# Weights and C spread by DMA, and a residual stream summed in PSUM, in a two-layer scan and expert kernel

## The chip, the cores and the metric

The kernel runs as one program on all 8 cores of a Trainium2 chip. Cores 2b and 2b+1 share batch b; nothing is exchanged between cores. The time of a run is that of the slowest core, in device microseconds (us). Each core has TensorE (PE), VectorE (DVE), ScalarE (ACT), GpSimd (POOL) and SyncE (SP), which only issues DMAs (ScalarE issues one more, a part of the context).

## What is computed

```python
x = x + tanh(g_xattn[0]) * xattn0(ctx, layernorm(x))   # state space scan gated by silu(z), z = layernorm(x)
x = x + tanh(g_ffn[0])   * ffn0(layernorm(x))          # 14 experts of 176, top 2, and a shared one of 352
x = x + tanh(g_xattn[1]) * xattn1(ctx, layernorm(x))
x = x + tanh(g_ffn[1])   * ffn1(layernorm(x))          # 16 experts of 128, top 2, and a shared one of 256
# xattn: u = silu(conv(in_proj(ctx)));  dt_lo, B, C = x_proj(u);  delta = softplus(dt_proj(dt_lo))
#        state = state * exp(delta * A) + (delta * u) * B;  y = sum_n state * C + D * u;  y * silu(z)
# ffn:   sum over experts e of combine[t, e] * down_e(silu(gate_e(x)) * up_e(x)), plus the shared expert
```

x is 4 x 256 tokens x 256 channels, the context 4 x 256 x 128, and the scan has 16 states. Every expert is computed for every token; `combine` is zero where it isn't one of the two chosen.

## The kernel before, in words

A core computes layer 0 for all 256 tokens of its batch, and layer 1 for its own 128 tokens. `order()` writes one list of steps by hand, and each engine walks through it and takes the steps that are its own, so this list is the order of the instructions on each engine. SP's order is written apart. Engines wait for each other by semaphores.

**First scans.** The 16 states go as 8 units of two. For unit g, TensorE spreads the two rows of B (`brep`) and of C (`crep`) over 128 partitions by a matmul with a column of `sel`; ScalarE makes the decays into PSUM (`decay`) and copies C to `c_now` (`ccopy`); VectorE multiplies and scans (`bmul`, `scan`); GpSimd multiplies with C (`cmul`, line 645; of the last unit VectorE does half); TensorE adds the units up in `ps_out[0]` by matmuls with the identity (`add_up`). There are five places for states, two for decays and two for C.

**Between.** The sum is gated by silu of the normed x (`gate`), turned by TensorE (`turn_y`), added to x in SBUF by VectorE, normed (`renorm`: statistics, the root by GpSimd at line 747, the scaling at 1344), turned again (`turn_x`) and copied to `xn_next`. The router's scores follow, a chain of small VectorE operations (`scores`, `softmax`, `rank`), which ends in `cw3`, the weight of every expert for every token. TensorE turns it (line 1237). ScalarE, VectorE and GpSimd split it into three bf16 parts (`cw_t`, `cw_rest`, lines 1003 to 1005, 1703 and 803).

**Experts of layer 0.** The hidden width is cut in 11 pieces j of 256, each in two halves: 22 steps k. In step k TensorE makes gate and up of step k (`gate_up`, 1172), ScalarE the tanh (995), VectorE the silu and the product (1694, 1603), and then the hidden rows are multiplied by the weight of their expert (`weigh`: GpSimd at 723, VectorE for steps 19 to 21). Steps 0 and 1 are the shared expert and need no weight. The weight is spread to hidden rows by a TensorE matmul with the 0/1 table `expert` (`cw_rep`, 1247) into `ps_t`, and copied to SBUF by ScalarE (`cw_copy`, line 1010, shown as line 816). The down matmul of step k - 3 (1213) stands behind gate and up of step k on TensorE. Beside this run the scans of layer 1 in half units on VectorE (1648, 1653) with `brep` and `crep` (1059) on TensorE and the products with C on GpSimd (768, 776); and layer 1's weights are split in a high part by ScalarE (`hi`) and a low one by GpSimd (`lo`, 715).

**Border to layer 1.** VectorE adds the experts to x (1431), makes statistics, picks the core's own tokens by the 0/1 scalars `keep` (1438, 1474), gates (1417); TensorE turns (1103) and the same norm follows. In waits TensorE multiplies an idle tile (`keep_warm`, 1043). Layer 1's experts (1187, 1229) close the program.

**SP** issues 9 small loads, six gate and up pieces of layer 0 (`raw(0, j)`, 512 KB each), 11 `down(0, j)`, `expert` (704 KB), and six `raw(1, j)`; then it waits until places of the first stage are free (the last of it is the split of B of layer 1), issues the other eight `raw`, and then each `down(1, j)` when its place is free. Tiles of the first stage lie in the places of the later weights.

## Time and profile before

| | |
|---|---|
| median of 3 runs (from, to) | 154.06 us (153.50, 154.12) |
| the profiled execution: own time | 153.74 us |
| its slowest core: span | 151.8 us |
| spans of the 8 cores | 150.9 to 151.8 us |
| busy: PE, DVE, ACT, POOL | 134.3, 123.2, 88.5, 93.7 us |

The span is the time from the first to the last instruction of a core; the run's own time is 1.94 us longer. The stages of the slowest core by the trace: first loads and projections to 18 us, scans of layer 0 to 47 us, gate, norm and the first gate and up to 55 us, router to 62 us, steps of layer 0's experts to 115.7 us, border to 127.5 us, layer 1's experts to 149.7 us.

Busy time of an engine counts its instructions and says nothing of whether anything waited for them. A row of the timeline gives the start and the summed duration of merged instructions; matmuls overlap, so what one costs is read from the start of one row to the start of the next. A matmul of fp32 stands as two entries in the trace and as one in the program's order.

### The profile page before, as it was taken

The page shows a single profiled execution, that of the slowest core. Times are in us where ns is not written, and L with a number is a line of the kernel's source. Part 1 is how long each engine was busy: PE and PEld are TensorE (multiplying, and loading weights), DVE is VectorE, ACT ScalarE, POOL GpSimd, SP SyncE. Part 2 cuts the span into 40 slices and gives each one's busy share as a digit, 9 for nine tenths or more (in the row PEclk, how much of TensorE's full clock was granted, in tenths as well). Part 3 has the DMA queues.
Part 4 walks back from the last instruction along what each step waited for, and adds up shares of the span by engine and source line. Part 5 has one row for each costly group of instructions (what it writes and reads, how often), then busy time and mean ns, then how long its engine had stood idle before and what let it go on. Part 6 is the DMA issues. An engine that isn't in the chain of part 4 may idle for free.

```text
span 151.6 us, 2391 instructions; the slowest of 8 cores (150.9 to 151.8 us)
## 1 busy us (share of the span) xinstructions
PE 134.3 (89%) x663; PEld 96.3 (64%) x663; DVE 123.2 (81%) x278; ACT 88.5 (58%) x202; POOL 93.7 (62%) x87
## 2 busy tenths in 40 slices
PE   6986575998797599989999999999999988999992
PEld 1452332453243398758887888888999535888892
DVE  0598999999998799998989889889845882868652
ACT  3269999969690122665947666684743322694540
POOL 4003357767682730285799998899899801099950
PEclk9996555599999999999999999999999999999999
DMA  5789999999500009998201102202202000000001
GB/s 140 146 267 349 315 244 319 318 318 385 211 8 0 0 13 275 268 305 321 70 18 54 69 6 69 69 0 69 69 4 69 0 0 2 4 0 0 2 0 35
DMA packets 7500, 18.23 MB, mean 120 GB/s; under 512 B 1088, under 2 KB 1856, under 8 KB 7488
## 3 DMA queue, kind: packets, MB, share of 16 engines
q1 hardware_dynamic: 7344, 17.96, 38.4%
q10 hardware_dynamic: 144, 0.13, 0.3%
q8 instruction: 5, 0.08, 0.2%
q14 instruction: 7, 0.06, 0.1%
HBM read 17.96 MB, written 0.13 MB: 119 GB/s over the span
## 4 chain that ended last, share of the span: by engine, by line
PE 60%; DVE 14%; ACT 10%; issue 7%; DMA 4%; POOL 3%; SPq 1%; DVEq 0%; ACTq 0%; POOLq 0%
PE ps_gu L1172 20%; PE ps_out L1213 9%; PE ps_gu L1187 7%; PE ps_out L1229 4%; PE ps_out L1087 4%; DMA ctx_t<-ctx_in 4%; ACT ps_decay L917 2%; PE ps_b L1043 2%; PE ps_b L1187 2%; PE ps_t L1247 2%; POOL wide_hl L715 2%; DVE state L1628 1%; DVE state L1641 1%; PE ps_b L1059 1%; PE ps_out L1070 1%
## 5 line engine op out<-in xcount | busy, mean ns | idle before, releaser
L1172 PE MATMUL ps_gu<-xn_next,wide_raw 128*128 128x256 f32 (+1 forms) x224 | 42.6, 338 | 0.5 <-ACT xn_next L816 0.5
L1172 PEld LDWEIGHTS ps_gu<-xn_next,wide_raw 128*128 128x128 f32 x224 | 35.0, 191 | 3.7 <-ACT xn_next L816 0.7
L995 ACT ACTIVATE th<-ps_gu 128x256 f32<-128x256 f32 x29 | 11.1, 384 | 26.9 <-PE ps_gu L1172 22.2
L715 POOL TENSOR_TENSOR wide_hl<-wide_raw,wide_hl 128x1024 fp32r<-128x1024 f32 x9 | 21.3, 2371 | 3.8 <-ACT wide_hl L816 3.0
L645 POOL TENSOR_TENSOR state<-state,c_now 128x1024 f32<-128x1024 f32 (+1 forms) x9 | 17.9, 1994 | 7.7 <-DVE state L1641 7.7
L1213 PE MATMUL ps_out<-down_w,hid 128*128 128x256 f32 x88 | 22.5, 384 | 0.0
L1653 DVE TENSOR_TENSOR_SCAN state<-ps_x,state 128x512 f32<-128x512 f32 x16 | 19.6, 1223 | 0.5
L1694 DVE SCALAR_TENSOR_TENSOR th<-th,ps_gu 128x256 f32<-128x256 f32 x29 | 12.1, 417 | 7.1 <-ACT th L995 6.9
L1213 PEld LDWEIGHTS ps_out<-down_w,hid 128*128 128x128 f32 x88 | 15.2, 190 | 2.1 <-issue 0.2
L1641 DVE TENSOR_TENSOR_SCAN state<-ps_decay,state 128x1024 f32<-128x1024 f32 x7 | 15.9, 2278 | 0.0
L733 POOL TENSOR_TENSOR down_lo<-down_w,down_hi 128x512 fp32r<-128x512 f32 x9 | 11.4, 1295 | 7.0 <-DVE cw L1588 7.0
L902 ACT ACTIVATE ps_x<-delta,a_neg 128x255 f32<-128x255 f32 x32 | 14.0, 474 | 0.9 <-DVE state L1653 0.8
L723 POOL TENSOR_TENSOR hid<-hid,z_normed 128x256 f32<-128x256 f32 x17 | 12.2, 729 | 2.8 <-ACT z_normed L816 2.0
L917 ACT ACTIVATE ps_decay<-delta,a_neg 128x255 f32<-128x255 f32 x32 | 13.3, 469 | 0.5 <-DVE state L1641 0.5
L1087 PE MATMUL ps_out<-state,const 128*128 128x512 f32 x24 | 12.1, 628 | 0.5 <-POOL state L645 0.5
L1648 DVE TENSOR_TENSOR state<-du,ps_b 128x512 f32<-128x512 f32 x16 | 10.8, 676 | 0.0
L816 ACT ACTIVATE wide_hl<-wide_raw 128x1024 fp32r<-128x1024 f32 x9 | 9.5, 1052 | 0.0
L776 POOL TENSOR_TENSOR acc<-acc,state 128x512 f32<-128x512 f32 x7 | 8.9, 1271 | 0.5
L1603 DVE TENSOR_TENSOR hid<-ps_gu,th 128x256 f32<-128x256 f32 x20 | 8.5, 424 | 0.7
L768 POOL TENSOR_TENSOR state<-state,c_now 128x512 f32<-128x512 f32 x7 | 8.9, 1272 | 0.0
L1187 PE MATMUL ps_gu<-wide_hl,xn_hi 128*128 128x512 f32 x28 | 7.9, 404 | 0.5 <-issue 0.5
L1087 PEld LDWEIGHTS ps_out<-state,const 128*128 128x128 f32 x24 | 4.6, 209 | 5.7 <-issue 4.3
(208 smaller groups left out, 247.1 us busy)
## 6 DMA issues: line engine op xcount, KB each, us to landing
wide_raw<-wide_in SPq DMA_DIRECT2D x20, 512.0 KB, 11.4
down_w<-down_in SPq DMA_DIRECT2D x20, 256.0 KB, 13.1
expert<-expert_in SPq DMA_DIRECT2D x1, 704.0 KB, 14.0
pack<-pack_in SPq DMA_DIRECT2D x2, 273.0 KB, 7.1
conv_w<-conv_in SPq DMA_DIRECT2D x2, 133.0 KB, 3.9
...
```

The costliest lines, as they stand in the source:

```text
L645: return ops.tensor_tensor(states, states, c.broadcast_to([P, halves.stop - halves.start, 2, L]), ALU.mult)
L715: nc.gpsimd.tensor_tensor(wide_hl[:, j, 0], wide_raw[:, j, 0], wide_hl[:, j, 1].bitcast(F32), ALU.subtract).then_inc(wide_lo_done, 1)
L723: nc.gpsimd.tensor_tensor(hid[:, i % HID_PLACES], hid[:, i % HID_PLACES], cw_now[:, n % 2], ALU.mult).then_inc(hid_by_pool, 1)
L902: ins = nc.scalar.activation(ps_x[:, i * L + 1:(i + 1) * L], delta[:, 1, h, 1:L], ACT.Exp, scale=a_neg[:, 1, n:n + 1])
L917: ins = nc.scalar.activation(ps_decay[g % 2][:, o + 1:o + L], delta[:, 0, h, 1:L], ACT.Exp, scale=a_neg[:, 0, n:n + 1])
L1087: mm = pe.matmul(ps_out[0][:], ident, unit(g)[:, :, i], start=False, stop=False)
L1172: mm = pe.matmul(gu_bank(arg)[:, out_cols], wide_raw[:, j, 1, first:first + P], xn_next[:, d, tokens], start=(d == 0), stop=(d == NH - 1))
L1187: mm = pe.matmul(gu_bank(arg)[:], xn, w, start=(i == 0), stop=(i == len(prods) - 1))
L1213: mm = pe.matmul(ps_out[tile][:, 0:D], hid[:, arg % HID_PLACES, at:at + P], down_w[:, j, blk * D:(blk + 1) * D], start=(j == blk == 0), st ...
L1641: nc.vector.tensor_tensor_scan(s, a[:], s, 0.0, ALU.mult, ALU.add).then_inc(scan_done, 1)
L1653: nc.vector.tensor_tensor_scan(s, ps_x[:], s, 0.0, ALU.mult, ALU.add).then_inc(scan_done, 1)
L1694: nc.vector.scalar_tensor_tensor(out=th[:, arg % HIDS], in0=th[:, arg % HIDS], scalar=1.0, in1=gu_bank(arg)[:, 0:PIECE], op0=ALU.add, op1= ...
```

## The change

1. **Weights of layer 0's experts.** `cw_rep`, `cw_copy`, the three-part split and the table `expert` go. The turned weights (a matmul with `gate_diag`, which also multiplies by tanh(g_ffn)) are copied to a 16-row fp32 tile, stored to a DRAM tensor `cw_far`, and spread from there by SP's DMAs, a row repeated over the hidden rows of its expert, 39 DMAs for steps 2 to 21, into four places. For steps 18 to 21 ScalarE copies them on to PSUM (`cw_place`) and VectorE multiplies (one step more than before).
2. **C of layer 1.** It is stored to a DRAM tensor `c_far` and spread in two DMAs of 512 KB, to `c_more` and, after the first scans, to `c_now`. Layer 1's `crep` and `ccopy` go.
3. **SP's order.** `raw(1, 0)` and `raw(1, 1)` go ahead of the downs; the store and the two spreads of C stand ahead of the eight late loads, which no longer wait for the split of B; the `down(1, j)` are issued among the weight spreads.
4. **Splits.** Splits 0 and 1 go into the first scans, behind `cmul` 1 and 3, the high part in places that are free; splits 2 to 5 to steps 6, 9, 12 and 15, split 6 to step 19. `D * u` of layer 1 is made by GpSimd ahead of the first `cmul`.
5. **Residual stream in PSUM.** x is put into `ps_x` and `ps_t` by identity matmuls (`inject`) ahead of the last sum, and the turned y is added on top. x goes into `ps_out` likewise before the down matmuls, and the own tokens are picked by matmuls with `keep_diag`. Statistics read PSUM, ScalarE copies x back (`x_kept`), and VectorE's additions and picks at 1479, 1431, 1438 and 1474 go. At the border 29 idle matmuls become 10, behind the first gate 5 become 2.
6. **Smaller moves.** z's norm and tanh go from unit 4 to unit 7 of the scans; in the last unit only one pair is added by VectorE (before, both).

TensorE where the first scans end, before (`ps_out<-state` sums, then the gate's turn, the idle matmuls, the turn of the normed x, and gate and up of the first step):

```order
L1082 MATMUL ps_out<-state,const 128x256 x4
L1075 MATMUL ps_out<-state,const 128x256 x2
L1103 MATMUL ps_x<-const,gated 128x128 x2
L1103 MATMUL ps_t<-const,gated 128x128 x2
L1043 MATMUL ps_gu<-idle 128x512 x5
L1103 MATMUL ps_x<-const,normed 128x128 x2
L1172 MATMUL ps_gu<-xn_next,wide_raw 128x128 x4
```

and after:

```order
L1150 MATMUL ps_out<-state,const 128x256 x4
L1196 MATMUL ps_x<-x,const 128x256
L1196 MATMUL ps_t<-x,const 128x256
L1142 MATMUL ps_out<-state,const 128x256 x2
L1144 MATMUL ps_out<-state,const 128x256
L1221 MATMUL ps_x<-const,gated 128x128 x2
L1221 MATMUL ps_t<-const,gated 128x128 x2
L1230 MATMUL ps_out<-x,const 128x256 x2
L1110 MATMUL ps_gu<-idle 128x512 x2
L1161 MATMUL ps_x<-const,normed 128x128 x2
L1257 MATMUL ps_gu<-xn_next,wide_raw 128x128 x4
```

Two matmuls of x stand ahead of the last sum, the sum has one matmul more, and two more stand with two idle ones ahead of the turn of the normed x.

TensorE in two steps of layer 0's experts, before (`ps_t<-cw_t,expert` is `cw_rep`, `ps_b<-bstack,sel` `brep`, `ps_t<-bstack,sel` `crep`):

```order
L1059 MATMUL ps_b<-bstack,sel 128x256 x2
L1247 MATMUL ps_t<-cw_t,expert 128x256
L1213 MATMUL ps_out<-down_w,hid 128x256 x2
L1059 MATMUL ps_t<-bstack,sel 128x128 x2
L1172 MATMUL ps_gu<-xn_next,wide_raw 128x256 x4
L1247 MATMUL ps_t<-cw_t,expert 128x256
L1213 MATMUL ps_out<-down_w,hid 128x256 x2
L1172 MATMUL ps_gu<-xn_next,wide_raw 128x256 x4
```

and after:

```order
L1126 MATMUL ps_b<-bstack,sel 128x256 x2
L1298 MATMUL ps_out<-down_w,hid 128x256 x2
L1257 MATMUL ps_gu<-xn_next,wide_raw 128x256 x4
L1298 MATMUL ps_out<-down_w,hid 128x256 x2
L1257 MATMUL ps_gu<-xn_next,wide_raw 128x256 x4
```

Per two steps two `cw_rep` and one `crep` are gone; nothing is added.

SP behind the first 26 loads, before (all that it issues until the end):

```order
L653 DMA expert<-expert_in 128x2816
L653 DMA wide_raw<-wide_in 128x1024 x14
L653 DMA down_w<-down_in 128x512 x9
```

and after, up to the weights of step 3:

```order
L682 DMA wide_raw<-wide_in 128x1024 x4
L711 DMA c_far<-rest 16x128
L714 DMA c_more<-c_far 128x1024
L717 DMA c_now<-c_far 128x1024
L682 DMA wide_raw<-wide_in 128x1024 x8
L734 DMA cw_far<-cw_t 16x256
L744 DMA z_normed<-cw_far 96x256
L744 DMA z_normed<-cw_far 32x256
L744 DMA z_normed<-cw_far 128x256
```

The store of the weights and all spreads stand in the same queue behind the eight late loads.

The diff, cut to its core:

```diff
-SPLIT_AT = (3, 6, 9, 12, 15, 18)
+SPLIT_AT = {2: 6, 3: 9, 4: 12, 5: 15}
+EARLY_SPLIT_AT = {1: 0, 3: 1}
+HIGH_PLACES = {0: 9, 1: 10}
-BY_VECTOR = (19, 20, 21)
+BY_VECTOR = (18, 19, 20, 21)
+CW_PLACES = 4
...
         def cw_out(m):
             if m is not None:
-                o.append(("cw_rep", m))
-                if m in BY_POOL:
-                    o.extend([("cw_copy", m), ("weigh", m)])
+                o.append(("weigh" if m in BY_POOL else "cw_place", m))
...
+            sp.wait_ge(proj_copied, 2)
+            sp.dma_start(c_far, rest[2 * GRP + NS:3 * GRP, 1, OWN:L]).then_inc(c_stored, 16)
+            sp.wait_ge(c_stored, 16)
+            for n, place in enumerate((c_more, c_now)):
+                if n:
+                    wait_weighted(sp, LAST_UNIT)
+                half = c_far[n * NQ:(n + 1) * NQ].rearrange("n l -> (n l)").unsqueeze(0).broadcast_to([P, NQ * OWN])
+                sp.dma_start(place[:].rearrange("p a b -> p (a b)"), half).then_inc(c_s[n], 16)
             sp.wait_ge(u_ready, 2 * NH)
             sp.wait_ge(dt_psum, 2)
-            sp.wait_ge(b_split, 2)
             sp.wait_ge(a_exp, 2)
             sp.wait_ge(skip_ready, 2)
             for j in range(EARLY_PLACES, NP[0]):
                 raw(0, j)
...
+            sp.wait_ge(cw_turned, 1)
+            sp.dma_start(cw_far, cw_t[:]).then_inc(cw_stored, 16)
+            sp.wait_ge(cw_stored, 16)
+            for i in range(UNWEIGHED[-1] + 1, FIRST[1]):
+                if i % 2 and i >= 7:
+                    down_next((i - 7) // 2)
+                before = i - CW_PLACES
+                if before in BY_POOL:
+                    sp.wait_ge(hid_by_pool, BY_POOL.index(before) + 1)
+                for rows, cols, e, tokens in cw_parts(i):
+                    weights = cw_far[e:e + 1, tokens].broadcast_to([rows.stop - rows.start, tokens.stop - tokens.start])
+                    sp.dma_start(cw_now[cw_place(i)][rows, cols], weights).then_inc(cw_s[cw_place(i)], 16)
...
@@ pool
             def lo(j):
-                if j == LAST_SPLIT:
-                    pool.wait_ge(acc_whole, 1)
...
             def weigh_hidden(i):
                 pool.wait_ge(hid_done, i + 1)
-                pool.wait_ge(cw_copied, n + 1)
+                pool.wait_ge(cw_s[cw_place(i)], cw_spread(i))
...
@@ scalar
+                elif what == "keep":
+                    for t in range(TOKENS[arg]):
+                        act.wait_ge(stat_done, X_NORM[arg] + t + 1)
+                        copy(x_own[:] if arg else x[:, t], turn_bank(t)[:, 0:D]).then_inc(x_kept, 1)
                 elif what == "own":
+                    for t in range(NH):
+                        act.wait_ge(stat_done, Z_NORM[1] + t + 1)
+                        copy(x[:, t], ps_out[t][:, 0:D]).then_inc(x_kept, 1)
...
@@ tensor
+                elif what == "inject":
+                    pe.wait_ge(x_s, 16)
+                    pe.wait_ge(dbu_done, NQ)
+                    pe.wait_ge(scan_done, NQ)
+                    for t in range(NH):
+                        pe.matmul(turn_bank(t)[:, 0:D], ident, x[:, t], start=True, stop=False)
+                elif what == "own":
+                    pe.wait_ge(diag_set, 1)
+                    for t in range(NH):
+                        pe.wait_ge(x_kept, NH + t + 1)
+                        for half in range(NH):
+                            mm = pe.matmul(pick_bank(t), keep_diag[:, half], x[:, t, half * OWN:(half + 1) * OWN],
+                                           start=(half == 0), stop=(half == 1))
+                        mm.then_inc(z_picked, 1)
+                        pe.matmul(turn_bank(0)[:, 0:D], keep_diag[:, t], x[:, t], start=(t == 0), stop=False)
+                    keep_warm(ps_b, 2)
...
+                elif what == "keep":
+                    if arg == 0:
+                        pe.wait_ge(c_copied, NQ)
+                        for t in range(NH):
+                            pe.wait_ge(x_kept, t + 1)
+                            pe.matmul(ps_out[t][:, 0:D], ident, x[:, t], start=True, stop=False)
+                        keep_warm(ps_gu[0], 2)
...
@@ vector
-            def add_ffn(t):
+            def z_stats(t):
                 dve.wait_ge(down_done, FFN.index((0, NP[0] - 1, t)) + 1)
-                nc.vector.scalar_tensor_tensor(out=x[:, t], in0=ps_out[t][:, 0:D], scalar=gate_f[:, 2:3], in1=x[:, t],
-                                               op0=ALU.mult, op1=ALU.add).then_inc(x_added, 1)
+                stats(Z_NORM[1] + t, ps_out[t][:, 0:D])
+                moments(Z_NORM[1] + t)
...
             def renorm(y):
                 for t in ts:
                     dve.wait_ge(y_psum, NH * y + t + 1)
-                    nc.vector.tensor_tensor(running(y, t), running(y, t), turn_bank(t)[:, 0:D],
-                                            ALU.add).then_inc(x_gated, 1)
-                    stats(X_NORM[y] + t, running(y, t))
+                    stats(X_NORM[y] + t, turn_bank(t)[:, 0:D])
```

## Rows read from the trace of the kernel before

**Rows 1.** Page: granted TensorE clock in 40 slices, tenths of full speed.
```profile
PEclk9996555599999999999999999999999999999999
```

**Rows 2.** Stretches: length, each engine's busy us (count), clock, DMA share, GB/s.
```profile
80.00:100.00 20.00, 20.00 (x106) 16.58 (x105) 18.27 (x29) 13.54 (x34) 18.66 (x18) 1.00 0.16 50
```

**Rows 3.** Timeline of TensorE over two steps: start, us, engine, line, operation.
```profile
84.46 1.89 PE L1172 MATMUL ps_gu<-xn_next,wide_raw 128*128 128x256 f32 x8
...
86.41 0.27 PE L1247 MATMUL ps_t<-cw_t,expert 128*128 128x256 bf16 x1
86.51 1.03 PE L1213 MATMUL ps_out<-down_w,hid 128*128 128x256 f32 x4
87.38 0.28 PE L1059 MATMUL ps_t<-bstack,sel 128*128 128x128 bf16 x2
87.49 1.95 PE L1172 MATMUL ps_gu<-xn_next,wide_raw 128*128 128x256 f32 x8
...
90.25 0.38 PE L1172 MATMUL ps_gu<-xn_next,wide_raw 128*128 128x256 f32 x1
```

**Rows 4.** Groups by shape, 66 to 116 us: busy, mean ns, idle before.
```profile
L715 POOL TENSOR_TENSOR wide_hl<-wide_raw,wide_hl 128x1024 fp32r<-128x1024 f32 x6 | 14.2, 2365 | 3.0 <-ACT wide_hl L816 3.0
L723 POOL TENSOR_TENSOR hid<-hid,z_normed 128x256 f32<-128x256 f32 x17 | 12.3, 732 | 2.7 <-ACT z_normed L816 2.6
L816 ACT ACTIVATE wide_hl<-wide_raw 128x1024 fp32r<-128x1024 f32 x5 | 5.2, 1049 | 0.0
```

**Rows 5.** Timeline of the first scans, 26 to 31 us.
```profile
26.55 1.67 ACT L917 ACTIVATE ps_decay<-delta,a_neg 128x255 f32<-128x255 f32 x4
...
29.25 2.36 POOL L645 TENSOR_TENSOR state<-state,c_now 128x1024 f32<-128x1024 f32 x1 [0.95 <-DVE state L1641]
30.33 2.28 DVE L1641 TENSOR_TENSOR_SCAN state<-ps_decay,state 128x1024 f32<-128x1024 f32 x1
```

**Rows 6.** Timeline where the first scans end, 46 to 52 us.
```profile
46.74 1.37 PE L1075 MATMUL ps_out<-state,const 128*128 128x256 f32 x4 [0.38 <-DVE state L1389]
48.26 0.88 DVE L1411 SCALAR_TENSOR_TENSOR gated<-ps_out,gate_f,z_silu 128x256 f32<-128x256 f32 x2 [0.30 <-PE ps_out L1075]
49.28 0.42 DVE L1479 TENSOR_TENSOR x<-x,ps_x 128x256 f32<-128x256 f32 x1
51.77 0.44 PE L1103 MATMUL ps_x<-const,normed 128*128 128x128 f32 x2 [1.07 <-DVE normed L1344]
```

**Rows 7.** Timeline from the turned weights to the first weighed down matmul.
```profile
62.03 0.38 ACT L816 ACTIVATE cw_t<-ps_t 128x256 bf16<-128x256 f32 x1 [0.51 <-PE ps_t L1237]
...
66.11 1.97 PE L1172 MATMUL ps_gu<-xn_next,wide_raw 128*128 128x256 f32 x8
...
68.63 1.10 PE L1213 MATMUL ps_out<-down_w,hid 128*128 128x256 f32 x4
```

**Rows 8.** Timeline of SP's queue, issues of the eight late loads.
```profile
54.88 4.82 SPq L653 DMA_DIRECT2D wide_raw<-wide_in  x8
```

**Rows 9.** Stretches: length, granted clock, DMA share, GB/s.
```profile
57.00:58.00 1.00, 1.00 0.38 143
...
71.00:72.00 1.00, 1.00 0.62 232
```

**Rows 10.** DMA issues: count, KB each, us from issue to landing.
```profile
out<-x_own SPq DMA_DIRECT2D x1, 128.0 KB, 1.7
```

**Rows 11.** Timeline of the border, 115 to 128 us.
```profile
115.66 3.67 PE L1213 MATMUL ps_out<-down_w,hid 128*128 128x256 f32 x16
...
117.08 0.42 DVE L1617 TENSOR_TENSOR hid<-hid,ps_t 128x256 f32<-128x256 f32 x1
...
119.57 0.47 DVE L1431 SCALAR_TENSOR_TENSOR x<-ps_out,gate_f,x 128x256 f32<-128x256 f32 x1
...
123.03 0.42 DVE L1417 SCALAR_TENSOR_TENSOR gated<-z_silu,z_acc 128x256 f32<-128x256 f32 x1
...
127.51 1.17 PE L1187 MATMUL ps_gu<-wide_hl,xn_hi 128*128 128x512 f32 x4 [0.52 <-issue]
```

356 lines of the change are left out of this document (167 added, 189 removed).

## The prediction

> **What bounds the kernel now.** I read the page first, then the stretches, then the timeline of the stage that takes most of the span. The page's clock line [rows 1] shows TensorE at full speed but for four slices, 15 to 30 us; the reader is to see that it fell while TensorE worked in pieces and came back when it had work without a break, and that it is high from 31 us to the end, where nearly everything that the change touches lies. The stretch from 80 to 100 us [rows 2] shows TensorE busy all 20.00 us, VectorE 18.27 and GpSimd 18.66: the expert steps are bound by TensorE, and two others stand close behind. The timeline of two steps [rows 3] gives the pace: gate and up start at 84.46 and two steps later at 90.25, so 5.79 us for two, 2.89 for one. By that, a TensorE instruction taken out there shortens the program by its own length, as long as VectorE and GpSimd keep up. The other stages (end of the scans, router, border) are chains of one short operation after another, in which only the longest chain counts.
>
> The sum is made against the profiled execution: span 151.8 us, own time 153.74, so 1.94 around the span. That is 0.32 under the median of 154.06 and inside the runs' 153.50 to 154.12.
>
> **First scans (18 to 46 us).** ScalarE gets the two high parts, 1.05 us each [rows 4], and GpSimd the two low parts, 2.37 us each [rows 4], ahead of units 2 and 4. The first high part stands before the copy of C for unit 2 and the decays of unit 3. These decays run from 26.55 to 28.22 and VectorE scans unit 3 at 30.33 [rows 5]: 2.1 us of room for 1.05. GpSimd's product of a unit takes 2.36 of a period of 3.31 (0.95 idle before it each time) [rows 5], so 2.37 us of extra work is made good in two and a half units; five units follow the first split and three the second, and a copy of C waits only for the unit two before it, so it lands within a few tenths. The weak point is TensorE, which waits for that copy at half clock and must then spread B for a later unit. I take +0.1; the bounds are 0 (all in the room) and +1.05 (the high part counts in full). z's norm and tanh move to the end of the scans behind the copy of unit 7, ahead of ScalarE's work for layer 1 and beside the last products, and cost nothing; if that cover went, about 1.1 us would stand before the gate (1024 columns in all, and ScalarE takes 1.05 for a high part of 1024 [rows 4]). The early loads lose 704 KB, and `raw(1, 0)` and `raw(1, 1)` come forward; both are behind what the first stage waits for. 0.
>
> **End of the scans to the router.** The last sum was two pairs, TensorE at 46.74 for 1.37 us, the gate at 48.26 [rows 6]. Two fp32 matmuls of 256 columns take 87.38 - 86.51 = 0.87 us [rows 3], one 0.43. TensorE has ended unit 6 by 46.36 (46.74 less the 0.38 that it waited), some 0.2 of it the result's way, so it is free at 46.1. After, there follow two matmuls of x (0.87), two and one of the last unit (1.30): 48.3, and 0.2 for the result, 48.5: +0.25 at the gate, since the x matmuls stand where TensorE used to wait. Then the addition to x, 0.42 us [rows 6], is out of the chain: -0.42, and -0.25 at the second half of the tokens, behind the root. But the turn of the normed x stood at 51.77 [rows 6], and now waits in TensorE's queue behind the second statistics (50.8: the gate's two halves end at 49.4, the first statistics begin at 49.5, and 0.42, the first mean and root factor, and 0.42 follow), ScalarE's copy (0.39), the matmul of x into `ps_out` (0.43) and two idle matmuls (0.43): 52.1. So gate and up of step 0 start 0.3 later, not earlier. The router's chain behind it starts when VectorE has ended layer 1's softplus, which starts 0.25 earlier, and when the logits are there, 0.3 later. I take +0.15 for the turned weights; bounds -0.4 (only the addition counts) and +0.6.
>
> **The first weights.** Before, the turned weights were copied at 62.03 and the first weighed down matmul (step 2) started at 68.63 [rows 7]. Now the weights go out to DRAM and back, in SP's queue behind the spread of C and the eight late loads. The reader is to see in the stretches [rows 9] how long these last: issued from 54.88 [rows 8], data moved from 57.6 to 71.7, 4.46 MB with one down in it, 305 to 315 GB/s. Now SP issues them when the last unit is multiplied, near 46.5 (TensorE's last pair, which waits for that, starts at 46.74 [rows 6]) instead of 54.88, with 0.52 MB of C ahead. 4.72 MB at that rate is 15.3 us; from 49.0 that ends at 64.4. The store is issued at 62.5 and ends behind it, near 65.0; two spreads of 96 and 32 rows follow (0.60 us for an issue of 128 rows [rows 8], 0.9 for these two), and 128 KB on an empty queue took 1.7 us from issue to landing [rows 10], the other way; I take 2.0. Landed at 67.9, GpSimd's product 0.73 [rows 4], down matmul of step 2 at 68.8. It used to be 68.63: +0.2, instead of the 1.3 us gained that TensorE could have (its gate and up of step 5 started at 66.11 [rows 7] and now start near 65.3, `cw_rep` and `crep` gone). TensorE stands still for some 1.6 us there. Bounds: 67.3, if the late loads are done at 62.5 and nothing queues (-1.3), and 71.5, if the store waits to 66 and each trip takes 3 us more (+2.9).
>
> The Trainium skill, page "DMA: Bandwidth & Descriptors", section "Queues, rings and completion order", says that each DMA engine consumes the descriptors of a ring in their order, which speaks against putting small urgent transfers behind large ones on one queue. By it the store is as late as worked out above; if the small transfers passed the large ones, step 2's matmul would come at about 67.3.
>
> **Steps of layer 0's experts.** From the down matmul of step 2 to gate and up of step 21, TensorE loses 18 `cw_rep` (steps 4 to 21) and 7 `crep`. One `cw_rep` costs 86.51 - 86.41 = 0.10, one `crep` 87.49 - 87.38 = 0.11 [rows 3]; each stands between two matmuls that start without a gap. 18 x 0.105 + 7 x 0.11 = 2.66 us. Two steps then take 5.79 - 0.32 = 5.47. Can the others follow? VectorE was busy 18.27 of 20.00 [rows 2], 6.91 steps of 2.89, so 2.64 us a step against 2.735: yes, by 0.1. GpSimd was busy 18.66, 2.70 a step, with a split every third step; it has one split fewer and one product fewer until step 18, so also yes, and at step 2 it no longer has a split ahead of the first product. ScalarE loses 17 copies. The spreads: steps share four places, so the weights of step i are asked for when step i - 4 is multiplied, about 11 us before GpSimd needs them; a step has one to three DMAs, up to 1.3 us to issue, and 2 us to land. That hides all of them. For steps 18 to 21 ScalarE copies to PSUM (0.38) in time for VectorE, which has no scan there. I take -2.6; bounds -2.8 and -1.2 (VectorE or GpSimd takes over at 2.8 us a step).
>
> **Border.** From gate and up of step 21, done at 115.73, to layer 1's first matmul at 127.51 it took 11.8 us [rows 11]. Say E is 0 at 115.73. VectorE's weighed product ends at 1.77 as before, two sums of `acc` follow to 2.75, the statistics of the first tokens to 3.6. TensorE ends the down matmuls at 3.55 (115.66 + 3.67, less one `cw_rep`), and the second statistics read PSUM at once, without the addition of 0.47 [rows 11]: they end at 4.1, the scale at 4.5. GpSimd has no split in its queue any more, so its roots come at 4.2 and 5.1 and are waited for by nothing. A new chain stands there: ScalarE's copy from PSUM to 4.5, two picks by TensorE and their result, 5.2, VectorE's subtraction 5.55, two products 6.2, two gatings 6.8 (before 7.72, from 123.03 + 0.42 [rows 11]). From the gate's end to layer 1's first matmul it took 127.51 - 123.45 = 4.06 [rows 11]; without the addition to x, 3.6. Sum 10.4: -1.4. The ten idle matmuls end before the turn needs TensorE. Bounds -2.2 (the picks are hidden) and -0.6 (each hand-over between engines costs 0.1 more, eight of them).
>
> **Layer 1's experts.** Same instructions, same bound on TensorE; split 6 comes earlier, 7 and 8 as before. 0.
>
> **Sum.** 0.1 for the scans, 0.2 at step 2 (the router's 0.15 lies under the wait for the DMAs), -2.6 for the steps, -1.4 for the border: -3.7. Span 148.1, own time 150.0; from the runs' median 150.4. I forecast 150.1.
>
> **The rivals.**
> A. *The first weights come late.* All terms stand but step 2: the store waits for slower loads, or the two trips take longer, +2.3: 152.4. For it: 4.7 MB are still moving, and reading one row of DRAM 128 times is in no row. Against it: the loads start 8 us earlier. Chance 0.15.
> B. *VectorE or GpSimd becomes the bound.* The steps gain 1.2 instead of 2.6, 151.5. For it: 18.27 and 18.66 of 20.00 [rows 2]. Against it: both lose work. Chance 0.10.
> C. *The clock falls.* The place is the wait before step 2's down matmul, 1.6 us or more without work. For it: the clock fell once in this trace in a stage of gaps and stayed at 1.2 GHz for 15 us [rows 1]. Against it: it held through the gap of 1.07 us before the turn at 51.77 [rows 6], and behind this wait TensorE works without a break, as it did when the clock came back. Every us at 1.2 GHz costs half a us; 7.4 us at the low level eat the whole gain of 3.7, and from there it is slower than before. As in slices 5 to 8, 15 us would cost 7.5: 157.5. If it comes back after 4 us, +2.0: 152.0. Chance 0.06 for the long one, 0.08 for the short.
> D. *The change doesn't shorten the steps*, as the matmuls taken out only filled gaps in which the next weights were loaded: then only the border's 1.4 and 0.3 of losses stay, -1.1: 152.6. For it: row by row the matmuls overlap. Against it: start to start the pair is the sum of its parts. Chance 0.05.
> The forecast as worked out has 0.56.
>
> **How the numbers follow.** Its own range is 148.8 to 151.0. Cases A, B, the short C and D lie at 151.5 to 152.6, so 148.4 to 152.6 leaves out about 0.17. What this kernel's measurement can tell from no change is 0.5%, 0.77 us: faster is below 153.3. The forecast, B, the short C and nearly all of D and A are faster: 0.86; same 0.06 (A at its bound); slower 0.08 (the long C, A and B together).
>
> **What would show it.** Right: two steps start 5.47 us apart between 80 and 100 us; the down matmul of step 2 between 67.9 and 69.5, with a wait of TensorE for a product of GpSimd ahead of it; no GpSimd row waiting for a DMA later; the border 10.4 us; the clock line at 9 from slice 9 on. Wrong: a digit 5 behind 60 us; waits of GpSimd for DMAs in the steps; VectorE without idle time at a pace of 2.8; a gap of TensorE before unit 5 of the scans.

## The result, and the profile after

The change took the median from 154.17 us (19 runs, 153.50 to 155.24) to 153.79 us (19 runs, 151.60 to 156.40). The ratio is 0.992, 95% interval 0.989 to 0.995: 0.8% faster, some 1.2 us by the ratio (the two medians differ by 0.4), where 150.1 us and a gain of 3.7 had been forecast, and outside the range of 148.4 to 152.6. The medians are of all runs and the ratio of the fast ones; the profiled execution of after, 154.15 us, is a slow one, so what is read from it below are waits on single cores: the wait for the first weights, the stretched sums at the border and the early splits are seen in fast runs too (`e5`, `e3`), the wait for the last weights in none.

The spread of the cores is the first thing to see. Before, the eight spans lay between 150.9 and 151.8 us. This is the list of spans of after:

```profile
core 0: 152.3 us, clock 0.933
core 1: 149.0 us, clock 0.931
core 2: 150.6 us, clock 0.932
core 3: 148.4 us, clock 0.941
core 4: 150.4 us, clock 0.932
core 5: 148.1 us, clock 0.941
core 6: 150.1 us, clock 0.943
core 7: 148.2 us, clock 0.942
```

The mean fell by 1.7 us, core 5 has the forecast span of 148.1 to the tenth, and core 0, which sets the time, is 0.5 us longer than before. The stages, by the starts of four instructions (the forecast's are those of before plus its terms):

| us | before, core 4 | forecast | after, core 0 | core 1 | core 5 |
|---|---|---|---|---|---|
| gate | 48.26 | 48.6 | 48.77 | 49.65 | 48.70 |
| down matmul of step 2 | 68.63 | 68.8 | 71.31 | 69.56 | 68.62 |
| down matmul of step 18 | 115.66 | 113.3 | 114.65 | 112.91 | 111.96 |
| first matmul of layer 1 | 127.51 | 123.7 | 127.97 | 124.63 | 123.72 |
| span | 151.8 | 148.1 | 152.3 | 149.0 | 148.1 |

Core 5 agrees at the end by luck, because two misses cancel: by step 18 it is 1.3 us ahead, and its border is 1.4 us longer than forecast.

The page's clock line, which answers [rows 1], has no 5 behind slice 8, but an 8 and a 7 at 118 to 126 us, the border of core 0, with its waits:

```profile
PEclk9999555589999999999999999999999879999999
```

The down matmul of step 2, with the wait that the forecast had put at 1.6 us ([rows 7] before), on core 0:

```profile
68.07 0.38 PE L1126 MATMUL ps_b<-bstack,sel 128*128 128x256 bf16 x2
71.31 1.10 PE L1298 MATMUL ps_out<-down_w,hid 128*128 128x256 f32 x4 [2.85 <-POOL hid L774]
```

and on core 5:

```profile
68.62 1.10 PE L1298 MATMUL ps_out<-down_w,hid 128*128 128x256 f32 x4 [0.24 <-POOL hid L774]
```

The same product was waited for 2.6 us longer on one core than on the other. The border on core 0 has a second wait of TensorE, for the product of step 21, whose weights had been asked for from 110.11 on and landed at 117.47, some 7 us later:

```profile
114.65 2.76 PE L1298 MATMUL ps_out<-down_w,hid 128*128 128x256 f32 x12
118.55 1.10 PE L1298 MATMUL ps_out<-down_w,hid 128*128 128x256 f32 x4 [1.15 <-DVE hid L1659]
```

At the border of core 5, which had no such wait, VectorE's rows answer those of [rows 11]:

```profile
114.06 0.42 DVE L1659 TENSOR_TENSOR hid<-hid,ps_t 128x256 f32<-128x256 f32 x1 [0.60 <-ACT ps_t L866]
114.40 0.42 DVE L1495 TENSOR_TENSOR acc_sum<-acc 128x256 f32<-128x256 f32 x1
114.85 1.37 DVE L1498 SCALAR_TENSOR_TENSOR acc_sum<-acc_sum,gate_f,skip 128x256 f32<-128x256 f32 x1
116.15 0.42 DVE L1404 BATCH_NORM_STATS2 stat<-ps_out 128x6 f32<-128x256 f32 x1
```

and GpSimd's beside them:

```profile
113.24 2.70 POOL L784 TENSOR_TENSOR down_lo<-down_w,down_hi 128x512 fp32r<-128x512 f32 x2
```

An operation on 256 elements a partition takes 1.37 us and ends 0.3 us behind GpSimd's two low parts (113.24 to 115.98); the statistics stand behind it. The product `hid<-hid,ps_t`, which reads one operand from PSUM, took its usual 0.42 within the first low part. The first sum fell at the change from one low part to the other and kept its 0.42 on this core; on core 1 it took 0.95.

The last suspect stands in the first scans. TensorE's wait for the copy of C behind the first high part was 1.03 us on every core before (here core 4) and 1.98 on every core after (here core 1), and a later wait of core 1 was 2.03:

```profile
26.73 0.61 PE L1059 MATMUL ps_out<-bstack,sel 128*128 128x256 bf16 x2 [1.03 <-ACT c_now L816]
```

```profile
27.14 0.61 PE L1126 MATMUL ps_out<-bstack,sel 128*128 128x256 bf16 x2 [1.98 <-ACT c_now L866]
...
40.09 0.39 PE L1126 MATMUL ps_out<-bstack,sel 128*128 128x256 bf16 x2 [2.03 <-ACT c_now L866]
```

Around the second wait, in stretches of two us of core 1 (busy time of TensorE, its weight loads, VectorE, ScalarE and GpSimd, then the granted clock, the DMA share and GB/s):

```profile
38.00:40.00 2.00, 0.07 (x1) 0.00 (x0) 2.00 (x3) 0.56 (x2) 2.00 (x2) 1.00 0.05 21
40.00:42.00 2.00, 1.91 (x5) 0.87 (x6) 2.00 (x2) 1.84 (x6) 1.67 (x1) 0.61 0.62 217
42.00:44.00 2.00, 2.00 (x4) 0.90 (x3) 2.00 (x3) 1.95 (x5) 1.77 (x2) 0.54 0.12 45
```

TensorE was idle for two us, and then its granted clock was 0.61 and 0.54 of full speed, mostly the lower of its two levels (1.2 GHz is 0.5), up to 44 us. So there were four suspects: the first weights' way through DRAM, the last weights' landing, the early splits, and GpSimd beside the sums of `acc`.

### The profile page after: what moved, and what is told of

Same layout as the page of the kernel before. It is cut to its first block, busy times and chain, and to the rows that moved or that the text cites. A ratio compares the mean times of both kernels' runs of the same rounds, so it can differ in the third digit from the quotient of the medians.

```text
span 152.3 us, 2280 instructions; the slowest of 8 cores (148.1 to 152.3 us)
## 1 busy us (share of the span) xinstructions
PE 130.5 (86%) x631; PEld 97.5 (64%) x631; DVE 118.6 (78%) x268; ACT 84.9 (56%) x187; POOL 91.1 (60%) x85
## 4 chain that ended last, share of the span: by engine, by line
PE 50%; ACT 12%; DMA 12%; DVE 11%; issue 7%; POOL 5%; SPq 1%; DVEq 0%; POOLq 0%
PE ps_gu L1257 15%; PE ps_gu L1272 7%; PE ps_out L1298 7%; DMA z_silu<-cw_far 4%; PE ps_out L1312 4%; ACT ps_decay L969 4%; DMA ctx_t<-ctx_in 3%; DMA z_normed<-cw_far 2%; PE ps_out L1155 2%; DVE state L1683 2%; DMA cw_far<-cw_t 2%; POOL hid L774 2%; PE ps_b L1272 2%; POOL state L674 2%; DVE state L1670 1%
## 5 line engine op out<-in xcount | busy, mean ns | idle before, releaser
L1257 PE MATMUL ps_gu<-xn_next,wide_raw 128*128 128x256 f32 (+1 forms) x224 | 41.9, 335 | 0.5 <-ACT xn_next L866 0.5
L1257 PEld LDWEIGHTS ps_gu<-xn_next,wide_raw 128*128 128x128 f32 x224 | 35.7, 191 | 4.2 <-ACT xn_next L866 0.7
L774 POOL TENSOR_TENSOR hid<-hid,z_normed 128x256 f32<-128x256 f32 x8 | 5.8, 730 | 18.5 <-DMA z_normed<-cw_far 18.5
L969 ACT ACTIVATE ps_decay<-delta,a_neg 128x255 f32<-128x255 f32 x32 | 13.3, 469 | 0.6 <-DVE state L1683 0.6
L1155 PE MATMUL ps_out<-state,const 128*128 128x512 f32 x24 | 12.8, 662 | 0.0
L804 POOL TENSOR_TENSOR rstd<-rstd,minus_half 128x1 f32<-128x1 f32 x7 | 3.8, 553 | 7.2 <-DVE rstd L1412 7.2
## 6 DMA issues: line engine op xcount, KB each, us to landing
down_w<-down_in SPq DMA_DIRECT2D x20, 256.0 KB, 11.8
```

Source lines behind the costliest of these rows:

```text
L969: ins = nc.scalar.activation(ps_decay[g % 2][:, o + 1:o + L], delta[:, 0, h, 1:L], ACT.Exp, scale=a_neg[:, 0, n:n + 1])
L1155: mm = pe.matmul(ps_out[0][:], ident, unit(g)[:, :, i], start=False, stop=False)
L1257: mm = pe.matmul(gu_bank(arg)[:, out_cols], wide_raw[:, j, 1, first:first + P], xn_next[:, d, tokens], start=(d == 0), stop=(d == NH - 1))
```

## The experiments

Every ratio is against the kernel before on the same chip; the chips' medians of before lay between 154.2 and 156.1 us, so ratios are compared, not times.

**Late loads moved** (`e1`). The eight late loads are issued one by one ahead of the spreads of steps 6 to 13.

```diff
-            for j in range(EARLY_PLACES, NP[0]):
-                raw(0, j)
-            for j in range(EARLY_PLACES, NP[1]):
-                raw(1, j)
...
+                if i >= 6 and late:
+                    raw(*late.pop(0))
```

> The changed kernel, but the eight late loads of weights are issued one ahead of each weight spread from step 6 on, not ahead of the store of the weights. Theory Q (the first trip is slow because the store and the first spreads stand behind 4 MB of loads in the same queue): the trip from the store to the spread takes about 1.4 us on all cores (it was 1.4 to 3.1), the down matmul of step 2 starts at 67.5 to 68.5 on every core instead of 68.3 to 71.3, and the time falls by 1 to 2 us, to 152.0 to 152.8. Rival L (the way to DRAM and back has this length and this scatter by itself, on cores that share a memory): step 2's down matmul stays between 68.3 and 71.3, its differences within a pair stay, and the time stays at 153.8 +-0.4. Second rival: the loads now collide with the later spreads; then steps behind 8 wait for weights and the time is above 154.

Ratio 1.055 (1.050 to 1.061). Nothing moved while the store ran (DMA share 0.03 at 64 to 66 us on core 5), and it took 1.43 to 1.46 us on six cores, still 2.2 and 2.4 on two. But from its spread to the first product it was 2.7 to 4.1 us, as in after (2.7 to 4.0). So the queue ahead explains nothing of the spread's scatter, and of the store's at most a part: on core 0 of after, where it took 3.0 us (63.49 to 66.48), the DMA share had fallen to 0.01 from 65 to 66 us, and the store was still out. L holds for the spread, and Q for no more than a part of the store. The second rival won the time: behind 512 KB loads the spreads took up to 13.1 us to land, and TensorE waited (core 5):

```profile
95.75 2.05 PE L1297 MATMUL ps_out<-down_w,hid 128*128 128x256 f32 x4 [2.74 <-POOL hid L773]
97.59 3.62 PE L1256 MATMUL ps_gu<-xn_next,wide_raw 128*128 128x256 f32 x8
```

Eight matmuls of gate and up took 3.4 us behind it, twice their 1.73: waiting cost clock as well.

**Splits out of the scans** (`e2`).

```diff
-SPLIT_AT = {2: 6, 3: 9, 4: 12, 5: 15}
+SPLIT_AT = {0: 3, 1: 6, 2: 9, 3: 12, 4: 15, 5: 18}
-EARLY_SPLIT_AT = {1: 0, 3: 1}
-HIGH_PLACES = {0: 9, 1: 10}
+EARLY_SPLIT_AT, HIGH_PLACES = {}, {}
```

> The changed kernel, but splits 0 and 1 stand in steps 3 and 6 of layer 0's experts again and splits 2 to 5 in steps 9, 12, 15 and 18, split 6 in 19; nothing is split in the first scans. Theory S (the early low parts make GpSimd late, TensorE waits about 2 us for the copy of C behind it, and on some cores its clock falls for the last sums): that wait and the fall at 40 to 44 us are gone, the gate starts at 48.4 to 48.8 on all cores instead of up to 49.7. In time that is worth 0 to 0.5 us, as the longest cores (gate at 48.8) didn't have the fall. Rival G: GpSimd has no room for the two splits in the steps (it was busy 18.66 of 20 us before): two splits of 2.37 us make it the bound, the steps take 1 to 3 us more in all and the time is 155 or more. No change at all would say that neither place costs.

Ratio 0.995 (0.991 to 0.998), no change against after. Theory S held at its place: the gate at 48.1 to 49.2, no clock under 1.00 from 36 to 48 us on any core. The steps kept their pace too on seven of the cores, against G (43.3 to 43.5 us from step 2 to step 18, 44.8 on core 3). What was won was lost at the end: the last weights came late again (TensorE waited up to 1.9 us), and VectorE's second sum took 1.37 us on six cores.

**First weights early** (`e4`). Steps 2 to 5 multiply by rows of x, spread when the gate is done.

```diff
+            sp.wait_ge(gated_done, NH)
...
-                    weights = cw_far[e:e + 1, tokens].broadcast_to(...)
+                    far = x_in[0:GRP // 2, 0] if i <= UNWEIGHED[-1] + CW_PLACES else cw_far
+                    weights = far[e:e + 1, tokens].broadcast_to(...)
```

> The changed kernel, but the weights of steps 2 to 5 are spread from rows of x in DRAM as soon as the gate is done, so that these four steps multiply by other numbers; the store and the spreads of steps 6 to 21 stay. This prices the whole first trip. Theory T (a part of the missing gain is the wait for the first weights, 0.2 to 2.9 us by core): the down matmul of step 2 starts within 0.3 us of the end of gate and up of step 5 on every core, at 67.3 to 68.5, the longest cores get 2 to 2.8 us shorter, those that waited little 0.3 to 1, and the time falls by about 2 us, to 151.5 to 152.3. Rival R (what is lost there would be lost anyway, since GpSimd, VectorE or the next spreads are late behind it): the steps start earlier but step 18's down matmul comes at the same time, and the time is 153.4 to 154. If the spread of step 6 then waits for the store, a new wait of about 1 us stands there.

Ratio 0.992 (0.988 to 0.996), median 153.86 us. T held in the trace: the down matmul of step 2 started at 67.8 to 69.7 without a wait on all eight cores. Yet the time did not move. It lies in R's band, but not for R's reason, as the steps kept their pace (43.7 us from step 2 to step 18, with a new wait of 0.5 before step 5): three of the cores, 0, 2 and 3, had 1.9 to 2.1 us of wait for the last weights instead. Removing one cause of several in a maximum over eight cores showed nothing.

**Six places** (`e5`).

```diff
-CW_PLACES = 4
+CW_PLACES = 6
-        ... z_silu[:, 0], z_silu[:, 1]), z_pick
+        ... z_silu[:, 0], z_silu[:, 1], normed[:, 0], normed[:, 1]), z_pick
-                if i % 2 and i >= 7:
-                    down_next((i - 7) // 2)
+                if i % 2 and i >= 9:
+                    down_next((i - 9) // 2)
```

> The changed kernel, but the spread weights have six places instead of four (two lie in the tile of the normed x), and each late down load is issued two steps later, so that the spreads of steps 8 to 21 are issued two steps (5.3 us) earlier; step 21's at about 104.8 instead of 110.1. Theory W (the last weights land late, up to 7 us behind their issue: TensorE waited up to 1.7 us for step 21's product on five of the eight cores): no engine waits for a DMA after step 6; the border is 11.7 to 12.1 us on all cores, instead of up to 13.3; the time falls by 0.5 to 1.3 us. Rival: the cores that wait there are not the longest, or the border waits for something else; then the time is 153.8 +-0.4. Six spreads at once in the beginning could also slow that of step 2: then its down matmul is above 71.3 on some core.

Ratio 0.990 (0.986 to 0.994). W held in the trace, on all eight cores: no wait for a late last weight, the border 11.7 to 11.8 us on each (11.7 to 13.3 in after). In time it can't be told from after (0.992), and the trace shows one reason: on core 0 of after the late product had put VectorE's sums behind GpSimd's low parts, and they took 0.42 and 0.48; with six places they fall beside them on every core, 0.96 to 0.98 and 1.37. One wait had hidden the other. The wait before step 2 stayed, 0.2 to 2.6 us.

**GpSimd behind the sums** (`e6`, on the six places).

```diff
-                    o.append(("acc_sum", 1))
+                    o.extend([("acc_sum", 1), ("down_lo", (1, 0))])
...
+                if n == 0:
+                    pool.wait_ge(acc_whole, 1)
+                if n == 1:
+                    pool.wait_ge(gated_done, 2 * NH)
                 pool.wait_ge(down_hi_done, n + 1)
```

> The kernel with six places, in which GpSimd's two low parts of the first down weights of layer 1 (1.25 us each, they ran beside VectorE's two sums of acc at the border) stand behind these sums, the second behind the gate. Theory P (the sums took 0.96 and 1.37 us instead of 0.51 and 0.42 before because GpSimd works on SBUF beside them; that is where the border's expected 1.4 us went): the two sums take 0.5 each, the first statistics come about 1.3 us earlier against TensorE's last down matmul, and the border is 10.4 to 10.8 us instead of 11.7 on every core; the time falls by 1.0 to 1.3 us. Rival Q (the fused multiply and add is slow by itself): its row still has 1.3 us, and the border stays at 11.7. Second rival: the low part behind the sums makes GpSimd's first root late by 0.3 to 0.6 us, and the border is 11.0 to 11.4.

Ratio 0.981 (0.978 to 0.984). VectorE on core 0:

```profile
115.29 0.42 DVE L1500 TENSOR_TENSOR acc_sum<-acc 128x256 f32<-128x256 f32 x1
115.74 0.49 DVE L1503 SCALAR_TENSOR_TENSOR acc_sum<-acc_sum,gate_f,skip 128x256 f32<-128x256 f32 x1
116.16 0.43 DVE L1409 BATCH_NORM_STATS2 stat<-ps_out 128x6 f32<-128x256 f32 x1
```

and GpSimd's two low parts, which now wait for it:

```profile
116.31 1.27 POOL L789 TENSOR_TENSOR down_lo<-down_w,down_hi 128x512 fp32r<-128x512 f32 x1 [1.57 <-DVE acc_sum L1503]
117.53 1.07 POOL L809 TENSOR_TENSOR rstd<-rstd,minus_half 128x1 f32<-128x1 f32 x2
119.98 1.27 POOL L789 TENSOR_TENSOR down_lo<-down_w,down_hi 128x512 fp32r<-128x512 f32 x1 [1.38 <-DVE gated L1494]
```

The same instruction takes 0.49 us, not 1.37, so Q is out. From step 18's down matmul to layer 1 it is 10.30 us (113.42 to 123.72), against 10.4 forecast and 11.73 to 11.76 with six places alone. This one wait is worth nearly 1% of the time. The second rival (late roots) isn't seen.

**Splits moved** (`e7`, on the six places): 0 to 2 into steps 2 and 3, none at the end.

```diff
+SPLIT_AT = {0: 2, 1: 2, 2: 3, 3: 7, 4: 10, 5: 13}
+HIGH_PLACES = {1: 9, 2: 10}
+EARLY_DOWNS, LAST_SPLIT_AT, FIRST_DOWNS_AT = 2, 16, 19
```

> The kernel with six places, in which the splits stand elsewhere: 0 to 2 in steps 2 and 3 of layer 0's experts, where GpSimd had been idle for 17 us, 3 to 6 in steps 7, 10, 13 and 16, none in the first scans and none at the end, so that GpSimd has done the first down weights before VectorE's sums of acc. Theories S and P together: no wait of TensorE above 1.3 us in the scans, no fall of the clock before the gate, gate at 48.1 to 48.9 (it was 48.5 to 49.7), and the sums of acc take 0.5 each, border 10.4 to 10.8. The step 2 wait stays. Time 151.0 to 152.2, ratio 0.978 to 0.985. Rival G: GpSimd's splits in steps 2 and 3 delay the first weighed products, or slow VectorE's router operations beside them by as much as they save; then step 2's down matmul is later by 1 us and the ratio is 0.985 to 0.99.

Ratio 1.001 (0.999 to 1.003), a miss, and the most telling run. Rival G had named the mechanism, slower router operations, but at 1 us; the down matmul of step 2 came at 73.5 to 75.1. The gate came at 48.1 to 49.2 and the sums at the border took 0.42 and 0.48, as expected. But VectorE's last router operations, on core 7 (0.19 us each in after):

```profile
61.41 0.19 DVE L1619 TENSOR_TENSOR mask<-mask,r_a 128x28 f32<-128x28 f32 x1
61.63 2.22 DVE L1622 SCALAR_TENSOR_TENSOR r_e<-r_e,row 128x28 f32<-128x28 f32 x1
63.89 2.26 DVE L1625 SCALAR_TENSOR_TENSOR z_pick<-r_e,mask 128x28 f32<-128x28 f32 x1
66.07 0.41 DVE L1737 SCALAR_TENSOR_TENSOR th<-th,ps_gu 128x256 f32<-128x256 f32 x1
```

and GpSimd's two splits beside them:

```profile
61.43 4.67 POOL L768 TENSOR_TENSOR wide_hl<-wide_raw,wide_hl 128x1024 fp32r<-128x1024 f32 x2 [8.54 <-ACT wide_hl L867]
```

Two operations on 28 elements take 2.2 us each: each stands until the split beside it ends, one split for each. TensorE, which turns the weights, waited:

```profile
66.20 1.22 PE L1323 MATMUL ps_t<-gate_diag,z_pick 128*128 128x128 f32 x4 [4.27 <-DVE z_pick L1625]
67.22 1.91 PE L1299 MATMUL ps_out<-down_w,hid 128*128 128x256 f32 x4
68.93 3.51 PE L1258 MATMUL ps_gu<-xn_next,wide_raw 128*128 128x256 f32 x8
```

4.27 us, and half speed for the next step.

**Two steps by TensorE** (`e3`, on the six places): a 0/1 table of 16 rows comes by DMA.

```diff
+BY_TENSOR = (2, 3)
...
+                elif what == "cw_rep":
...
+                        mm = pe.matmul(cw_bank[:, cols], expert[:, first:first + P], cw_t[:, tokens], start=True, stop=True)
```

> The kernel with six places, in which the weights of steps 2 and 3 are spread by TensorE again (one fp32 matmul of 256 columns each with a 0/1 table, 0.43 us, and a copy by ScalarE), all later ones by DMA. Theory T (the first trip by DMA is late by 0.2 to 2.9 us by core, and the slowest core sets the time): no wait of TensorE ahead of the down matmuls of steps 2 to 5 on any core; against the six places, every core pays 0.86 us for the two matmuls, those that waited 1.3 to 2.6 get 0.4 to 1.7 back. The spans of the cores lie closer together; time 152.6 to 153.4, ratio 0.983 to 0.989. Rival: the trip for steps 4 and 5 is late too (waits before the down matmul of step 4), or the spread of the cores comes from the first loads and the clock; then the ratio stays at 0.990.

Ratio 0.988 (0.985 to 0.992), in the band of T, but not to be told from the 0.990 of the six places. Its mechanism held: no wait before steps 2 to 5 on any core, and the spans within 1.7 us (148.8 to 150.5) instead of 3.2.

**Both** (`e8`): `e7` and `e3` together.

> Six places, the splits moved, and the weights of steps 2 and 3 spread by TensorE: the two changes before together. If each cause named is a cause of its own, the gains add: spans of all cores at 147.5 to 149.0, time 150.0 to 151.3, ratio 0.972 to 0.980, and so what was forecast for the change. If the first trip only hides behind something else (GpSimd's splits in steps 2 and 3), the ratio is that of the moved splits alone, 0.978 to 0.985.

Ratio 1.012 (1.009 to 1.015), a miss: it has `e7`'s wait of 4.28 us in the router and pays the two matmuls on top.

**Splits behind the router** (`e9`, on `e6`).

```diff
+SPLIT_AT = {0: 3, 1: 4, 2: 7, 3: 10, 4: 13, 5: 16}
+EARLY_SPLIT_AT = {}
```

> The kernel whose low down weights wait for the sums (ratio 0.981), with splits 0 and 1 in steps 3 and 4 of layer 0's experts, behind the router, instead of the first scans, and splits 2 to 6 in steps 7, 10, 13, 16 and 19. Theory S (the early splits cost 0.1 to 1.5 us at the gate, by core): gate at 48.1 to 49.0 instead of 48.6 to 50.4, 0.5 to 1.0 us less on the longest cores; ratio 0.975 to 0.979. Theory P adds: the router's operations of VectorE must not stretch again, since no split stands beside them (0.2 us each, where they took 2.2 with splits in step 2). Rival: GpSimd's split in step 4 makes the product of step 3 late, which takes back what the gate gains; ratio 0.981.

Ratio 0.969 (0.964 to 0.974), more than expected. A part of that is the chip: on it before itself took 155.66 us, and the longest core of before had a mean span of 152.9 us, on `e6`'s chip 152.0. From span to span this run is 0.7 us shorter than `e6` (mean of the longest cores 148.9, 149.6), inside the 0.5 to 1.0 expected. No core's clock fell before the gate. From TensorE's wait for the first copy of C (24.0 to 26.2 us by core) to the gate it took 24.06 to 24.40 us; in after 24.17 to 25.52, before 23.60 on seven cores. The early splits had cost 0.1 to 1.4 us by core. What scatters now is the first wait itself, behind the first loads: 2.2 us between the cores, 1.1 before.

**All three** (`e10`): `e9` and `e3`.

> As the run with splits behind the router, and the weights of steps 2 and 3 spread by TensorE (0.86 us on every core), so that nothing waits for the first trip. If the trip's scatter (step 2's product 2.7 to 4.1 us behind its spread, the store 1.4 to 3.2) is what is left between the cores, their spans lie within 1 us, at 147.5 to 148.5 and the ratio is 0.970 to 0.977. Rival: the two matmuls cost as much as the mean wait, and the longest core is set by the first loads; then the ratio is that of the run without them, +-0.002.

Ratio 0.967 (0.962 to 0.972), median 150.26 us where before had 155.66. Against `e9` the mean span is the same (147.5) and the mean of the longest 0.4 less (148.5, 148.9); the ratios overlap, and differ by the 0.002 that the rival allowed. The trace bears the rival out: the spans are 146.9 to 148.3 us, within 1.4 and not 1, and from the first wait for the copy of C to the end every core takes 122.9 to 123.4. What is left between the cores is the start of that wait, 23.95 to 25.39 us, behind the first loads. It is the fastest of all and faster than both kernels shown.

**Matmuls added** (`e12`, on `e6`).

```diff
+                    if arg in EXTRA:
+                        pe.matmul(ps_t[:, 0:L], idle[:, 0:P], idle[:, 0:L], start=True, stop=True)
```

> The kernel whose low down weights wait for the sums, with one idle bf16 matmul of 256 columns into ps_t ahead of each down matmul of steps 2 to 14 (13 of them; they stand where the spreading of the weights by TensorE stood, and nothing waits for them). It prices one of the matmuls taken out. By the start-to-start reading (0.105 us) the steps from 2 to 18 get 13 x 0.105 = 1.4 us longer. If what was taken out cost more than its own row (the fp32 matmuls behind it start later, too: 47.03 us before against 43.34 after for 16 steps, 3.7 for 18 and 7 matmuls, 0.147 each), they get 1.9 longer. A rival says that the pace of the steps was set by something else (a wait of the engines for each other), and that matmuls added cost 0 to 0.5 in all.

From the down matmul of step 2 to that of step 18, 44.43 us (core 7, 67.95 to 112.38) instead of 43.34: 1.09 for the 12 of the 13 that stand between, 0.09 each. Start to start each took 0.11; one gate and up beside them took 1.73 instead of 1.91. The row's own price holds; the larger number is out.

**Spread from SBUF** (`e13`, on `e9`): no store.

```diff
-            sp.dma_start(cw_far, cw_t[:]).then_inc(cw_stored, 16)
-            sp.wait_ge(cw_stored, 16)
...
+                    weights = cw_t[e:e + 1, tokens].unsqueeze(1).broadcast_to([1, rows.stop - rows.start, ...])
```

> The kernel with the splits behind the router (ratio 0.969), in which the store of the turned weights to DRAM is gone and every spread reads its row from the SBUF tile of the turned weights. It prices the way out: the store took 1.43 to 3.17 us by core, and the first spread can be issued at the store's time, 63 us. Theory L (the two trips each have their own length and scatter): the first product comes 1.4 to 1.9 us earlier against the copy of the turned weights, TensorE waits 0 to 0.3 before the down matmul of step 2 on every core instead of up to 1.67, the longest cores get 1.3 us shorter and the ratio is 0.960 to 0.965. Rival: 96 to 128 rows read out of one SBUF partition take longer than out of DRAM (the spread's landing was 2.0 to 6.6 us); then the wait before step 2 grows or GpSimd waits in later steps as well, and the ratio is 0.97 to 1.0. Second rival: the longest core is set by the first loads (its first wait stood at 26.2 us instead of 24.0), and the ratio stays at 0.969.

Ratio 1.234 (1.228 to 1.240), the rival, and far beyond its number: on core 0 a spread landed after 3.6 to 13.5 us (median 8.4), 128 KB after 10.8 where it was 4.4 in after. The first product came 6.4 us behind the issue of its spread (62.82 to 69.20, core 0), where in `e9` it came 4.2 to 5.8 behind the issue of the store. The DMA engines were not idle meanwhile. On core 0, with only spreads on their way:

```profile
66.00:67.00 1.00, 1.00 (x6) 0.84 (x5) 0.97 (x3) 1.00 (x3) 0.97 (x1) 0.81 0.83 31
```

The share of 0.83 is a mean over 16 DMA engines; a transfer on one of them would show 0.06 at most. So the spread kept at least 13 of them at work, and they moved 31 GB/s between them; in `e9`, where the rows come out of DRAM, a share of 0.41 moved 137 GB/s in the same stretch. It was the single transfers that took longer. Why they did, for the one source partition or for something else, no run tells.

## Why the prediction was wrong

**First scans: failed at the step that it called weak.** +0.1 was taken from bounds of 0 to +1.05; the early splits cost 0.1 to 1.4 us. The "2.1 us of room for 1.05" was that of the decays; the copy of C had none, and TensorE's wait for it grew by 0.95 on every core, 1.03 to 1.98, and is 1.03 again where the early splits are gone (`e2`, `e9`). GpSimd's room was summed over five units, but TensorE waits for the copy of C in the middle of them (2.03 us on core 1), and the clock that fell behind this wait was not in the term at all. On core 4, the latest gate, there was no such fall; there the clock came back from its first low stretch only at 33 us, after 20.5 us, where it took at most 17.1 on its other cores and on every core of before, `e2` and `e9`. `e5` shows the same on three cores, so the early splits are the likely cause of this too. The rest of the gate's delay was 0.5 (24.07 against 23.60) where 0.25 was worked out.

**First weights: right on the best cores, failed as one number.** 68.8 was forecast; the cores had 68.25 to 71.31. The step that failed is taking landing times as one value when eight cores each draw their own and the slowest sets the time: the store 1.43 to 3.15 us, from spread to product 2.74 to 3.96. The late loads were over when worked out, before 65 us on core 0, so it was the two trips. Rival A had this in mechanism and size (+2.3), on some cores; its chance of 0.15 didn't count that any of eight cores is enough. "That hides all of them" failed for the last steps: step 21's spread was asked for when GpSimd had multiplied step 17, at 110.11, some 6 us before VectorE had its rows ready (116.15) and not the 11 us worked out, and landed after 7. `e5` shows this one by itself.

**Steps: direction right, size too small.** -3.7 (47.03 to 43.34), not -2.6. VectorE and GpSimd followed the pace, against B, and D fell. Between 80 and 100 us two steps start 5.40 us apart, where 5.47 was forecast. The 18 `cw_rep` and 7 `crep` between these two down matmuls took 2.1 and 0.8 us start to start, 0.2 more than forecast, and a matmul put back cost what its row says (`e12`). What the prediction put at nothing is what stands behind them: gate and up took 0.55 us more in sum than in after, the down matmuls 0.26. [rows 3] couldn't show it, as it is one of the shortest pairs of the stage (5.65 to 6.09, 5.88 in the mean). Another one of before:

```profile
98.09 1.03 PE L1213 MATMUL ps_out<-down_w,hid 128*128 128x256 f32 x4
98.96 0.28 PE L1059 MATMUL ps_t<-bstack,sel 128*128 128x128 bf16 x2
99.07 1.95 PE L1172 MATMUL ps_gu<-xn_next,wide_raw 128*128 128x256 f32 x8
100.94 0.27 PE L1247 MATMUL ps_t<-cw_t,expert 128*128 128x256 bf16 x1
101.06 1.10 PE L1213 MATMUL ps_out<-down_w,hid 128*128 128x256 f32 x4
102.00 1.89 PE L1172 MATMUL ps_gu<-xn_next,wide_raw 128*128 128x256 f32 x8
103.73 0.38 PE L1059 MATMUL ps_b<-bstack,sel 128*128 128x256 bf16 x2
103.94 0.27 PE L1247 MATMUL ps_t<-cw_t,expert 128*128 128x256 bf16 x1
104.05 0.60 PE L1213 MATMUL ps_out<-down_w,hid 128*128 128x256 f32 x2
```

5.96 us. Gate and up behind `crep` take 1.87 here (99.07 to 100.94) and mostly 1.78, without it 1.73; in after they take 1.73, but for one of 1.91 and the four last of 1.78. What held them there was not tested and stays open.

**Border: the step "GpSimd has no split in its queue any more" failed.** 10.4 was forecast, 11.7 came on the cores without other waits, and 10.30 with GpSimd out of the way (`e6`): the chain itself was right. Before, GpSimd's rows were

```profile
115.13 2.52 POOL L733 TENSOR_TENSOR down_lo<-down_w,down_hi 128x512 fp32r<-128x512 f32 x2
118.47 2.36 POOL L715 TENSOR_TENSOR wide_hl<-wide_raw,wide_hl 128x1024 fp32r<-128x1024 f32 x1 [0.82 <-DVE acc_sum L1426]
```

The two low parts were over but for 0.2 us when the sums began at 117.41 (0.51 and 0.42 us), and the split waited for the sums (`acc_whole`). The change put that split ahead of the low parts and took the wait out, so that the low parts fell beside the sums; I saw only that GpSimd would be free for its roots. The Trainium skill, page "SBUF — State Buffer", section "SBUF: two separate sides", says that VectorE with two SBUF inputs and GpSimd reading SBUF share a port pair as an exclusive lock, held for the whole instruction. By it the sums wait for GpSimd's low parts; the traces agree, with 1.37 against 0.49 us here (`e6` differs from `e5` in nothing but the place of the low parts) and 2.22 against 0.19 in the router (`e7`).

**Clock.** Rival C looked at step 2's wait; there, 2.85 us idle on core 0, the clock held. It fell instead in the first scans of cores 1 and 2 and at the border of core 0, where the wait of 1.15 us for step 21 and a gap ahead of the picks stood close together:

```profile
118.00:120.00 2.00, 1.10 (x4) 0.68 (x4) 1.89 (x10) 0.35 (x1) 0.42 (x1) 1.00 0.00 0
120.00:122.00 2.00, 1.83 (x8) 1.68 (x9) 1.06 (x7) 1.11 (x4) 1.10 (x2) 0.65 0.00 0
122.00:124.00 2.00, 2.00 (x8) 1.36 (x7) 1.15 (x5) 0.69 (x2) 0.00 (x0) 0.50 0.00 0
```

**Layer 1: right.** 24.29 us before (core 4), 24.33 on core 0 after.

**The sum.** With the four causes removed (`e10`) the median is 150.26 us, and the ratio of 0.967 is flattered by the chip. From span to span, on that chip, the mean core fell by 4.3 us (151.8 to 147.5) and the mean of the longest by 4.4 (152.9 to 148.5), more than the 3.7 forecast, because the steps gave 1.1 more. The missing gain was thus not off the critical path: it was given back at the gate, at step 2 and at the border, on some cores more than on others, and the time is that of the core on which most of it met. Against the forecast's stages, core 0 of after was 2.5 us late at step 2, made up 1.2 in the steps and lost 2.9 at the border. The own time of before stood 2.4 to 2.5 us above its longest span in the mean, not 1.94, and 1.8 in every changed kernel: 0.6 us of every ratio is not from the spans at all, and its cause is open.
